# The second attention of a fused block: products from the values' PSUM bank, differences on one engine, and a constant moved into a matmul sum

## The chip, the cores and the metric

The kernel is one program on 8 cores of one Trainium2 chip. Two cores share a batch entry of 512 tokens, and each core produces 256 tokens of the output; nothing is exchanged between cores. The metric is the device time in microseconds (us) of the slowest core. In rows of the profile PE is TensorE's matmuls, PEld its weight loads, DVE is VectorE, ACT ScalarE, POOL GpSimd.

## What is computed

A block of two attentions and a feed-forward network, each with a residual. The network runs after the first attention and again after the second. The stage of interest is the second attention: 16 query heads share 8 key and value heads of width 16, and it mixes heads within one token, not tokens.

```python
n = jnp.sqrt(jnp.sum(x * x, axis=-1, keepdims=True))
x = x / jnp.maximum(n, 1e-06)
p = jnp.einsum('...d,ed->...e', x, R)
feats = jnp.concatenate([jnp.sin(p), jnp.cos(p)], axis=-1) / math.sqrt(F)
# qp, kp = feats of rotated q and k; k and v repeated to 16 heads
kv = jnp.einsum('bhsf,bhsd->bsfd', kp, v)
out = jnp.einsum('bhsf,bsfd->bhsd', qp, kv)
return out.reshape(b, s, HID) @ Wo.T + bo
```

Since sin a sin b + cos a cos b is cos(a - b), the weight of a query head h and a key head k is a sum over 8 features of cos(p_q - p_k), that is 8 - 2 times the sum of sin squared of half the difference, up to the constant factor.

## The kernel before

Tensors have 128 partitions. In this stage a partition is a token, and a core's 256 tokens are two tiles t. The order of all work is written by hand: each engine has its own list (`@block.sync`, `gpsimd`, `scalar`, `vector`, `tensor`), and lists meet only in semaphores.

The stage runs as follows. TensorE projects queries, keys and values, then multiplies rotated queries and keys with the random matrix (`random_features`, L1370 to L1377, signals `p_ready`). Between these it computes the values, `values_b(0)` ahead of the last features and `values_b(1)` (L1366, L1400) after the last part of the other tile's up projection. The values of both tiles lie in one PSUM bank, `V_OUT`. "The other tile" is a third tile of 128 tokens (`0o`, `1o`) of the network before this stage; its `hidden_rest` on VectorE (L343) feeds `ffn_down("0o")` on TensorE (L1401), and `keep_busy` (L1080) issues filler matmuls behind it.

VectorE scales the features and takes their fraction (L981 to L988, `phases`). `differences` (L300, L303) subtracts each key head's phase from each query head's: 512 elements per half tile. VectorE makes three halves, GpSimd the fourth (L497). ScalarE takes the sine and the square of each half (L664, L670), copies the values from PSUM to SBUF with a factor -2/8 (`v_b`, L677), and GpSimd adds their bias (L501). `mixes` (L998) sums the squares over 8 features into weights, and `mixes_ready` (L1004) adds the constant -4. `products` (L289, L292) multiplies the 16 x n weights with n value heads of 16: VectorE takes key heads 0, 1, 4 and 5, GpSimd 2, 3, 6 and 7 and adds the products of heads 6 and 7 (`pair_sum`, L494), in both tiles.

TensorE sums the products over key heads with a permutation matrix `by_place` as the moving operand (L1413), seven terms for each tile t and column group g, into the banks `SUMS[t][g]`, and signals `otr_ready`. VectorE and ScalarE spread the sums (L1042, L690), TensorE adds the residual (L1419), contracts (L1429, with `C_PLACE`), and the output projection and the last network follow. For the residual of the other tile VectorE adds the down projection and `xbias` (L1033, `x2_oth`), then GpSimd the output bias (L510, `xb2`), and L1419 waits for that.

Of the kernel before, what the change touches and what calls it, by code (L numbers as in the profile page):

```python
# [24 lines left out]
P = 128  # L25
# [73 lines left out]
def shape_constants(half):  # L99
# [15 lines left out]
    c[:, C_PLACE:C_PLACE + HD] = place  # L115
    c[:, C_PLACE + 3 * HD:C_PLACE + 4 * HD] = place
# [35 lines left out]
def hybrid_block(nc, x, wqkv, wout, wb, wo, up_q, dn_q, lora, cols, rows, table, table2, out):  # L152
    with ExitStack() as ctx:
# [76 lines left out]
        v_bias = sb("v_bias", [P, P])  # L230
        xout = xn[:, 2:4, :]

        s = {}
        for n in ("ident_in table_in x_in0 x_in1 x_in2 qkv_in0 qkv_in1 vec_in row_in lora_in up_in dn_in out_in wb_in wo_in table2_in moved_in0 moved_in1 "
                  "y_out0 y_out1 lora_hi lora_lo bias_r sel_r slopes_neg exps_small exps decay_ready qkv_hi qkv_lo "
                  "out_hi out_lo wb_hi wb_lo wo_hi wo_lo scale_ps ab_ps scaled dequantised up_hi up_lo dn_hi dn_lo v_zero r_block "
                  "ln_chain eps_set variances sd_ready k_proj q_proj qT_ready kT_ready v_proj v_ready k_tr k_dec q_dec mask_act mask_pool u_ready state_chain "
                  "scores_ready probs_ready pv_done o_ready o_hi o_lo attn_out xb0 xb1 xb2 xb3 scores_moved probs_pool x1_ready x2_ready x2_oth "
                  "qk_b v_b_proj v_b rope_parts rope_pool q_sq squares_ready p_ready v_bias v_moved norm_chain norm_sq norm_root phase_chain phase_ready diff_dve diff_pool sin_ready sq_sin "
                  "mix_sums mix_ready prod_dve prod_pool prod_pair otr_ready spread_dve spread_act mixed_ready mixed_hi mixed_lo attn_b_out y_ready").split():  # L240
            s[n] = ctx.enter_context(nc.semaphore(n))
# [47 lines left out]
        def products(e, t, k0, k1):  # L289
# [4 lines left out]
                                   v_b[:, t, :].rearrange("p (k d) -> p k d", k=HKV)[:, k0:k1].unsqueeze(2).broadcast_to([P, n, H, HD]),  # L294
# [90 lines left out]
        def _(pool):  # L385
# [88 lines left out]
            bias_to(1, xbias[:, 2:3, :], xn[:, 3:4, :], W_BDN)  # L474
            pool.wait_ge(s["wo_hi"], 1)
# [9 lines left out]
            def pool_products(i):  # L485
                pool.wait_ge(s["v_b"], 1)
                pool.wait_ge(s["mix_ready"], i + 1)
                products(pool, i // 2, *K_POOL[i % 2]).then_inc(s["prod_pool"], 1)

            def pair_sum(t):  # L490

                pool.wait_ge(s["prod_pool"], 2 * t + 2)
                pair = prod[t][:, (HKV - 2) * D:].rearrange("p (k c) -> p k c", k=2)
                pool.tensor_tensor(pair[:, 0], pair[:, 0], pair[:, 1], ALU.add).then_inc(s["prod_pair"], 1)  # L494
# [7 lines left out]
            pool_products(0)  # L502
            pool_products(1)
            pair_sum(0)
            pool_products(2)
            pool_products(3)
            pair_sum(1)

            pool.wait_ge(s["x2_oth"], 1)
            pool.tensor_tensor(xres[:, 0, :], x2[:, 2, :], row[:, W_BO:W_BO + D], ALU.add).then_inc(s["xb2"], 1)  # L510

        @block.scalar
        def _(act):
# [75 lines left out]
            act.activation(v_bias[:], row[:, W_BVB:W_BVB + P], ACT.Copy, scale=-2.0 / NE).then_inc(s["v_bias"], 1)  # L589
# [66 lines left out]
            def sines(i):  # L656

                t, half = i // 2, i % 2
                if i == 3:
                    act.wait_ge(s["diff_pool"], 1)  # L660
                else:
                    act.wait_ge(s["diff_dve"], i + 1)
# [14 lines left out]
            act.activation(v_b[:], V_OUT[:, 0:2 * P].rearrange("p (t c) -> p t c", t=2), ACT.Copy, scale=-2.0 / NE).then_inc(s["v_moved"], 1)  # L677
# [8 lines left out]
            act.wait_ge(s["mix_ready"], 4)  # L686
# [16 lines left out]
        def _(dve):  # L703
# [296 lines left out]
            def mixes_ready(t, half):  # L1000

                k0, k1 = K_HALVES[half]
                dve.wait_ge(s["mix_sums"], 2 * t + half + 1)
                dve.tensor_scalar(mix_of(t, k0, k1), mix_of(t, k0, k1), float(-NE // 2), None, ALU.add).then_inc(s["mix_ready"], 1)  # L1004

            def mixed_products(t, half):
                dve.wait_ge(s["v_b"], 1)
                dve.wait_ge(s["mix_ready"], 2 * t + half + 1)
                products(dve, t, *K_DVE[half]).then_inc(s["prod_dve"], 1)
# [17 lines left out]
            mixed_products(1, 0)  # L1027
            mixes_ready(1, 1)
            mixed_products(1, 1)

            dve.wait_ge(s["xb1"], 2)
            dve.wait_ge(s["down_done0o"], 1)
            dve.tensor_tensor(x2[:, 2, :], T[0][:, 0:D], xbias[:, 2, :], ALU.add).then_inc(s["x2_oth"], 1)  # L1033

            for g, t, h0, c0, c1 in ((0, 0, 0, 0, HD), (0, 1, 0, 0, HG), (0, 1, 0, HG, HD), (1, 1, SPREAD_ACT, 0, HD)):
# [3 lines left out]
                if g:  # L1039
# [4 lines left out]
                                  head_mask[:, h0:HG].unsqueeze(1).unsqueeze(3).broadcast_to([P, nc_, nh, HG]), ALU.mult).then_inc(s["spread_dve"], 1)  # L1044
            for kt in range(KT):
# [18 lines left out]
        def _(pe):  # L1064
# [46 lines left out]
            def tok(ps, a_hi, a_lo, cols_, w_hi, w_lo, c0, c1):  # L1111

                for kt in range(KT):
                    ins = three(ps, (a_hi[:, kt, cols_], a_lo[:, kt, cols_]),
                                (w_hi[:, kt, c0:c1], w_lo[:, kt, c0:c1]), kt == 0, kt == KT - 1)
# [288 lines left out]
            for t in range(2):  # L1404

                for half in range(2):
                    for sem, n, ks in (("prod_dve", 2 * t + half + 1, range(*K_DVE[half])),
                                       ("prod_pair", t + 1, (HKV - 2,)) if half else ("prod_pool", 2 * t + 1, range(*K_POOL[half]))):
                        pe.wait_ge(s[sem], n)
                        for g in range(KT):  # L1410
                            for k in ks:
                                c0 = k * D + g * P
                                ins = pe.matmul(SUMS[t][g][:, 0:P], prod[t][:, c0:c0 + P], by_place, start=k == 0, stop=k == HKV - 2)  # L1413
                            if k == HKV - 2:
                                ins.then_inc(s["otr_ready"], 1)

            pe.wait_ge(s["xb2"], 2)
# [99 lines left out]
```

## Time and profile before

| quantity | value |
|---|---|
| median of 3 runs | 118.26 us (118.23 to 118.65) |
| the profiled execution | 118.24 us |
| its span on the slowest core (core 5) | 116.4 us |
| spans of the 8 cores | 115.5 to 116.4 us |
| busy: TensorE, VectorE, ScalarE, GpSimd | 102.7, 78.5, 57.6, 55.8 us |

The span runs from the first to the last instruction of a core. Busy times are averages over stages with different limits, so the rows further down are read by stage. In a timeline row stand the start in us from the span's start, the us it lasts, engine, line, operation, output and inputs, the shapes and the count; a bracket gives the idle time before it and what released it. Ends of matmuls are modelled.

### The profile page before, as it was taken

Reading aid. Unit: us, or ns where it says so; the run is one execution under the profiler, and the core shown is the slowest. Engines: PE = TensorE matmul, PEld = TensorE weight load, DVE = VectorE, ACT = ScalarE, POOL = GpSimd, SP = SyncE. Lnnn points to the kernel's source line nnn. Section 1 sums busy time; section 2 is a strip of 40 time slices with the busy share of each in tenths; the row PEclk is TensorE's granted clock in tenths of the full one; section 3 lists DMA queues with packets and bytes.
Section 4 is the critical chain, followed back from the end, with each engine's and each line's share of the span. In section 5 each row is a group of like instructions: output and inputs, shape, how many; then the busy total and the mean of one; then the engine's idle time right before and its main releaser. Section 6 shows DMA issues by size and latency. Waiting matters only on the chain.

```text
span 116.4 us, 2155 instructions; the slowest of 8 cores (115.5 to 116.4 us)
## 1 busy us (share of the span) xinstructions
PE 102.7 (88%) x834; PEld 85.9 (74%) x834; DVE 78.5 (67%) x178; ACT 57.6 (49%) x125; POOL 55.8 (48%) x50
## 2 busy tenths in 40 slices
PE   0945999999979998799999999997687999999990
PEld 0313986995416755389999999996676969799990
DVE  0598264959999779975667753589999656744311
ACT  5134799999933474485332143259903535223200
POOL 7019900962927999797991401506696700000000
PEclk9996579999999999999999999999999999999999
DMA  2999999981000200000000100000000000000011
GB/s 55 236 277 297 315 255 277 319 293 41 3 0 0 82 14 0 0 0 6 0 0 0 45 0 6 0 0 0 0 6 3 3 0 6 0 0 0 0 45 45
DMA packets 2762, 7.65 MB, mean 66 GB/s; under 512 B 448, under 2 KB 1088, under 8 KB 2496
## 3 DMA queue, kind: packets, MB, share of 16 engines
q1 hardware_dynamic: 2608, 7.45, 22.0%
q8 instruction: 6, 0.10, 0.4%
q10 hardware_dynamic: 144, 0.07, 0.2%
q14 instruction: 4, 0.03, 0.1%
HBM read 7.12 MB, written 0.26 MB: 63 GB/s over the span
## 4 chain that ended last, share of the span: by engine, by line
PE 69%; DVE 22%; DMA 4%; issue 2%; ACT 1%; SPq 0%; DVEq 0%
PE bank L1068 9%; PE bank L1070 9%; PE bank L1069 9%; PE bank L1226 5%; DMA xin<-x 4%; PE bank L1108 3%; PE bank L1179 3%; PE bank L1413 3%; DVE v_pad L303 3%; PE bank L1083 2%; DVE rs_t L711 2%; PE bank L1077 2%; DVE xn L730 2%; PE bank L1124 2%; PE bank L1244 2%
## 5 line engine op out<-in xcount | busy, mean ns | idle before, releaser
L1068 PE MATMUL bank<-dn_hi,h_hi 128*128 128x256 f32 x40 | 11.5, 288 | 1.8 <-DVE h_lows L343 1.8
L1226 PE MATMUL bank<-q_heads,kT 128*128 128x512 f32 x24 | 12.1, 605 | 0.8 <-DVE attending L276 0.8
L631 ACT ACTIVATE h_hi<-bank 128x512 fp32r<-128x512 f32 x10 | 6.0, 600 | 10.8 <-PE bank L1070 9.0
L1069 PE MATMUL bank<-dn_hi,h_lows 128*128 128x256 f32 x40 | 11.3, 282 | 0.0
L343 DVE SCALAR_TENSOR_TENSOR h_lows<-bank,h_hi 128x512 fp32r<-128x512 f32 x10 | 6.8, 687 | 6.6 <-ACT h_hi L631 6.6
L1070 PE MATMUL bank<-dn_lo,h_hi 128*128 128x256 f32 x40 | 11.2, 281 | 0.0
L1068 PE MATMUL bank<-xT_hi,up_hi 128*128 128x256 f32 (+1 forms) x36 | 10.1, 280 | 0.0
L1070 PE MATMUL bank<-xT_lo,up_hi 128*128 128x256 f32 (+1 forms) x36 | 10.0, 278 | 0.0
L1069 PE MATMUL bank<-xT_hi,up_lo 128*128 128x256 f32 (+1 forms) x36 | 10.0, 278 | 0.0
L409 POOL TENSOR_TENSOR decay<-decay,cst 128x1024 f32<-128x1024 f32 x2 | 4.8, 2394 | 8.9 <-ACT decay L554 8.9
L1068 PEld LDWEIGHTS bank<-dn_hi,h_hi 128*128 128x128 f32 x40 | 7.5, 188 | 2.0 <-DVE h_lows L343 2.0
L1077 PE MATMUL bank<-cst,xn 128*128 128x128 f32 x22 | 4.6, 317 | 3.8 <-DVE xn L730 3.8
L1077 PEld LDWEIGHTS bank<-cst,xn 128*128 128x128 f32 x22 | 2.5, 152 | 7.1 <-DVE xn L730 4.1
L1070 PEld LDWEIGHTS bank<-dn_lo,h_hi 128*128 128x128 f32 x40 | 7.6, 189 | 0.0
L1069 PEld LDWEIGHTS bank<-dn_hi,h_lows 128*128 128x128 f32 x40 | 7.5, 188 | 0.0
L391 POOL TENSOR_TENSOR wb_lo<-wb_f,wb_hi 128x256 fp32r<-128x256 f32 x6 | 4.3, 736 | 5.9 <-ACT wb_hi L530 5.8
L1069 PEld LDWEIGHTS bank<-xT_hi,up_lo 128*128 128x128 f32 x36 | 6.8, 189 | 0.1
L1068 PEld LDWEIGHTS bank<-xT_hi,up_hi 128*128 128x128 f32 x36 | 6.8, 189 | 0.1
L1070 PEld LDWEIGHTS bank<-xT_lo,up_hi 128*128 128x128 f32 x36 | 6.8, 189 | 0.0
L1226 PEld LDWEIGHTS bank<-q_heads,kT 128*128 128x128 f32 x24 | 3.9, 189 | 3.4 <-issue 3.1
L690 ACT ACTIVATE v_pad<-bank,cst 128x128 f32<-128x128 f32 x11 | 3.1, 379 | 6.1 <-DVE up_f L1004 4.9
L517 ACT ACTIVATE rs_t<-mv,eps 128x2 f32<-128x2 f32 (+1 forms) x6 | 1.8, 296 | 8.5 <-DVE mv L744 4.3
(206 smaller groups left out, 325.2 us busy)
## 6 DMA issues: line engine op xcount, KB each, us to landing
up_f<-up_q SPq DMA_DIRECT2D x1, 1024.0 KB, 12.9
dn_f<-dn_q SPq DMA_DIRECT2D x1, 1024.0 KB, 17.6
wb_f<-wb SPq DMA_DIRECT2D x1, 896.0 KB, 14.0
wb_f<-wqkv SPq DMA_DIRECT2D x2, 384.0 KB, 6.3
attending<-lora SPq DMA_DIRECT2D x1, 768.0 KB, 9.9
row<-rows SPq DMA_DIRECT2D x1, 576.0 KB, 14.0
xin<-x SPq DMA_DIRECT2D x2, 256.0 KB, 3.8
cst<-table SPq DMA_DIRECT2D x1, 372.5 KB, 7.6
```

Source lines behind the costliest of these rows:

```text
L303: return e.tensor_tensor(difference_of(t, k0, k1), phase[:, t, 0:128].rearrange("p (h e) -> p h e", e=NE).unsqueeze(1).broadcast_to([P, n, ...
L343: dve.scalar_tensor_tensor(out=dst, in0=ps, scalar=0.0, in1=low(h_hi[:, ms, cols_]), op0=ALU.max, op1=ALU.subtract).then_inc(s[f"h_lo{k}"], 1)
L391: pool.tensor_tensor(qkv_lo[:, kt, c0:c1], qkv_f[:, kt, c0:c1], low(qkv_hi[:, kt, c0:c1]), ALU.subtract).then_inc(s["qkv_lo"], 1)
L409: pool.tensor_tensor(decay[:, sl, :], decay[:, sl, :], cst[:, C_CAUSAL:C_CAUSAL + P].unsqueeze(1).broadcast_to([P, HG, P]), ALU.mult).then ...
L631: act.activation(h_hi[:, ms, cols_], ps, ACT.Relu).then_inc(s[f"h_hi{k}"], 1)
L1068: pe.matmul(ps, a_hi, b_hi, start=start, stop=False)
L1069: pe.matmul(ps, a_lo, b_hi, start=False, stop=False)
L1070: return pe.matmul(ps, a_hi, b_lo, start=False, stop=stop)
L1077: ins = pe.transpose(features(ps)[:, kt, j * P:(j + 1) * P], xn[:, t, kt * P:(kt + 1) * P], ident)
L1108: ins = pe.matmul(ps, w_hi[:, kt, c0:c0 + P], xT_lo[:, kt, cols_], start=False, stop=last and kt == KT - 1)
L1179: pe.matmul(M[m][:, cols_], w[:, kt, (KT + m) * P:(KT + m + 1) * P], xT_hi[:, kt, cols_], start=half == 0 and kt == 0 and w is qkv_hi, sto ...
L1226: pe.matmul(S[i % 2][:, :], slot_keys(kT[:, g, :], sl), q_heads[:, g, h0:h0 + nh, QSLICE[sl]], start=True, stop=True).then_inc(s["scores_r ...
```

## The change

The weights' constant leaves VectorE: weight times values is now (sum of squares) times values on the elementwise engines, and TensorE adds -4 times the sum of the values of all key heads as one more term of its sum. The factor -2/8 goes into the constant matrix `C_PLACE`. VectorE reduces the values' PSUM bank to their sums (`v_sum`), GpSimd scales and repeats these over 8 heads (`v_less`), and TensorE starts every sum with them. The values' bias becomes a first matmul in `values_b`. VectorE's products read the values from PSUM, GpSimd's from the SBUF copy. VectorE makes all four differences, with `hidden_rest` between the second and the third. In tile 1 GpSimd only has heads 2 and 3, and TensorE sums heads 6 and 7 itself. The residual of the other tile is finished by VectorE behind tile 0's spread; GpSimd adds its output bias early. Three filler matmuls stand ahead of the sums in place of two.

```diff
-    c[:, C_PLACE:C_PLACE + HD] = place
+    c[:, C_PLACE:C_PLACE + HD] = -2.0 / NE * place
...
-        WARM_START, WARM_PHASES, WARM_LAST = 2, 2, 13
+        WARM_START, WARM_PHASES, WARM_LAST = 2, 3, 13
...
-        K_DVE, K_POOL = [(0, 2), (4, 6)], [(2, 4), (6, HKV)]
+        K_DVE, K_POOL = [[(0, 2), (4, 6)], [(0, 2), (4, 6), (6, HKV)]], [[(2, 4), (6, HKV)], [(2, 4)]]
...
+            pool.wait_ge(s["xb1"], 2)
+            pool.tensor_tensor(xbias[:, 2, :], xbias[:, 2, :], row[:, W_BO:W_BO + D], ALU.add).then_inc(s["xb1"], 1)
...
-            pool.wait_ge(s["phase_ready"], 2)
-            differences(pool, 1, *K_HALVES[1]).then_inc(s["diff_pool"], 1)
-
-            pool.wait_ge(s["v_bias"], 1)
+            def pool_products(t, half):
+                pool.wait_ge(s["mix_sums"], 2 * t + half + 1)
+                products(pool, t, *K_POOL[t][half], v_b[:, t, :]).then_inc(s["prod_pool"], 1)
+
+            pool.wait_ge(s["v_sum"], 1)
+            pool.tensor_scalar(v_less[:], v_sum[:].unsqueeze(2).broadcast_to([P, 2, HG, HD]), float(-NE // 2), None, ALU.mult).then_inc(s["v_less"], 1)
             pool.wait_ge(s["v_moved"], 1)
-            pool.tensor_tensor(v_b[:], v_b[:], v_bias[:].unsqueeze(1).broadcast_to([P, 2, P]), ALU.add).then_inc(s["v_b"], 1)
...
-            pool.wait_ge(s["x2_oth"], 1)
-            pool.tensor_tensor(xres[:, 0, :], x2[:, 2, :], row[:, W_BO:W_BO + D], ALU.add).then_inc(s["xb2"], 1)
+            pool_products(0, 0)
+            pool_products(0, 1)
+            pool.wait_ge(s["prod_pool"], 2)
+            pair = prod[0][:, (HKV - 2) * D:].rearrange("p (k c) -> p k c", k=2)
+            pool.tensor_tensor(pair[:, 0], pair[:, 0], pair[:, 1], ALU.add).then_inc(s["prod_pair"], 1)
+            pool_products(1, 0)
...
+            def mixed_products(t, i):
+                dve.wait_ge(s["v_moved"], 1)
+                dve.wait_ge(s["mix_sums"], 2 * t + min(i, 1) + 1)
+                products(dve, t, *K_DVE[t][i], V_OUT[:, t * P:(t + 1) * P]).then_inc(s["prod_dve"], 1)
...
             differ(0, 1)
+            hidden_rest(dve, "0o", 1)
             differ(1, 0)
-            hidden_rest(dve, "0o", 1)
+            differ(1, 1)
+            dve.wait_ge(s["v_moved"], 1)
+            dve.tensor_reduce(v_sum[:], V_OUT[:, 0:2 * P].rearrange("p (t k d) -> p t d k", t=2, k=HKV), AX.X, ALU.add).then_inc(s["v_sum"], 1)
             mixes(0, 0)
-            mixes_ready(0, 0)
+            mixes(0, 1)
             mixed_products(0, 0)
-            mixes(0, 1)
-            mixes_ready(0, 1)
+            mixed_products(0, 1)
             mixes(1, 0)
-            mixed_products(0, 1)
-            mixes_ready(1, 0)
+            mixed_products(1, 0)
             mixes(1, 1)
-            mixed_products(1, 0)
-            mixes_ready(1, 1)
             mixed_products(1, 1)
-
-            dve.wait_ge(s["xb1"], 2)
-            dve.wait_ge(s["down_done0o"], 1)
-            dve.tensor_tensor(x2[:, 2, :], T[0][:, 0:D], xbias[:, 2, :], ALU.add).then_inc(s["x2_oth"], 1)
+            mixed_products(1, 2)
...
+                if t == 0:
+                    dve.wait_ge(s["xb1"], 3)
+                    dve.wait_ge(s["down_done0o"], 1)
+                    dve.tensor_tensor(xres[:, 0, :], T[0][:, 0:D], xbias[:, 2, :], ALU.add).then_inc(s["x2_oth"], 1)
...
-                return tok(V_OUT[:, t * P:(t + 1) * P], xT_hi, xT_lo, tile(t), wb_hi, wb_lo, 6 * P, 7 * P)
+                pe.wait_ge(s["v_bias"], 1)
+                pe.matmul(V_OUT[:, t * P:(t + 1) * P], cst[:, C_BLOCK:C_BLOCK + P], v_bias[:], start=True, stop=False)
+                return tok(V_OUT[:, t * P:(t + 1) * P], xT_hi, xT_lo, tile(t), wb_hi, wb_lo, 6 * P, 7 * P, first=False)
...
+                if t == 0:
+                    steps = (("prod_dve", 1, (0, 1)), ("prod_pool", 1, (2, 3)), ("prod_dve", 2, (4, 5)), ("prod_pair", 1, (6,)))
+                else:
+                    steps = (("prod_dve", 3, (0, 1)), ("prod_pool", 3, (2, 3)), ("prod_dve", 4, (4, 5)), ("prod_dve", 5, (6, 7)))
+                pe.wait_ge(s["v_less"], 1)
+                for g in range(KT):
+                    pe.matmul(SUMS[t][g][:, 0:P], v_less[:, t].rearrange("p h d -> p (h d)"), by_place, start=True, stop=False)
+                for step, (sem, n, ks) in enumerate(steps):
+                    pe.wait_ge(s[sem], n)
+                    for g in range(KT):
+                        for k in ks:
...
-            pe.wait_ge(s["xb2"], 2)
+            pe.wait_ge(s["xb2"], 1)
+            pe.wait_ge(s["x2_oth"], 1)
```

## Rows read from the trace of the kernel before

**Rows 1.** Cores: span and mean granted clock.

```profile
core 5: 116.4 us, clock 0.971
```

**Rows 2.** Chain of waits, in time: start, us, engine, output, line.

```profile
87.98 1.24 DVE attending L292
```

**Rows 3.** Busy by stretch: length, PE, PEld, DVE, ACT, POOL, clock, DMA share, GB/s.

```profile
80.00:82.00 2.00, 0.79 (x7) 0.57 (x5) 2.00 (x3) 1.97 (x6) 2.00 (x2) 1.00 0.00 0
...
88.00:90.00 2.00, 1.22 (x11) 1.03 (x10) 1.90 (x4) 0.65 (x3) 1.21 (x2) 1.00 0.01 4
```

**Rows 4.** Groups by line and form, 72 to 100 us: busy us, mean ns.

```profile
L1413 PE MATMUL bank<-cst,attending 128*128 128x128 f32 x28 | 3.4, 278 | 0.8 <-DVE attending L292 0.8
```

**Rows 5.** Timeline of TensorE, 80 to 94 us.

```profile
82.55 0.39 PE L1068 MATMUL bank<-dn_hi,h_hi 128*128 128x256 f32 x1 [1.77 <-DVE h_lows L343]
...
84.53 1.95 PE L1413 MATMUL bank<-cst,decay 128*128 128x128 f32 x16
86.88 1.60 PE L1413 MATMUL bank<-cst,decay 128*128 128x128 f32 x12 [0.40 <-DVE decay L292]
89.26 3.39 PE L1413 MATMUL bank<-cst,attending 128*128 128x128 f32 x28 [0.78 <-DVE attending L292]
92.57 1.13 PE L1419 MATMUL bank<-after,cst 128*128 128x256 f32 x4
93.63 1.08 PE L1429 MATMUL bank<-decay,cst 128*32 128x128 f32 x32
```

**Rows 6.** Timeline of VectorE, 77 to 93 us.

```profile
77.39 0.62 DVE L981 TENSOR_TENSOR dn_f<-bank,rs_y 128x192 f32<-128x192 f32 x2 [0.35 <-PE bank L1375]
...
78.27 0.35 DVE L988 TENSOR_TENSOR dn_f<-dn_f 128x192 f32<-128x192 f32 x1
78.65 0.69 DVE L303 TENSOR_TENSOR v_pad<-dn_f 128x512 f32<-128x512 f32 x1
79.26 0.35 DVE L988 TENSOR_TENSOR dn_f<-dn_f 128x192 f32<-128x192 f32 x1
79.53 2.37 DVE L303 TENSOR_TENSOR v_pad<-dn_f 128x512 f32<-128x512 f32 x2
81.82 0.68 DVE L343 SCALAR_TENSOR_TENSOR h_lows<-bank,h_hi 128x512 fp32r<-128x512 f32 x1
82.42 0.67 DVE L998 TENSOR_REDUCE up_f<-v_pad 128x64 f32<-128x512 f32 x1
...
83.42 0.69 DVE L292 TENSOR_TENSOR decay<-up_f,after 128x512 f32<-128x512 f32 x1
...
85.60 1.23 DVE L292 TENSOR_TENSOR decay<-up_f,after 128x512 f32<-128x512 f32 x1
...
92.47 1.29 DVE L1042 TENSOR_TENSOR decay<-bank,cst 128x512 f32<-128x512 f32 x2 [0.89 <-PE bank L1413]
```

**Rows 7.** Timeline of GpSimd, 79 to 93 us.

```profile
79.69 1.66 POOL L303 TENSOR_TENSOR v_pad<-dn_f 128x512 f32<-128x512 f32 x1 [4.67 <-DVE dn_f L988]
...
85.22 1.05 POOL L292 TENSOR_TENSOR decay<-up_f,after 128x512 f32<-128x512 f32 x1 [0.20 <-DVE up_f L1004]
...
91.79 0.73 POOL L510 TENSOR_TENSOR after<-after,row 128x256 f32<-128x256 f32 x1
```

**Rows 8.** Timelines of VectorE and GpSimd, 38 to 43 us.

```profile
39.09 0.69 DVE L796 TENSOR_TENSOR dn_f<-dn_f,bank 128x512 f32<-128x512 f32 x1
...
38.72 3.77 POOL L440 TENSOR_TENSOR up_lo<-up_f,up_hi 128x512 fp32r<-128x512 f32 x3
```

**Rows 9.** Timeline of VectorE at 27 us; line L400: ns min/median/max, starts.

```profile
27.14 0.42 DVE L832 TENSOR_TENSOR attending<-bank,cst 128x256 f32<-128x256 f32 x1
...
L400 POOL TENSOR_SCALAR sel_r<-cst x1: 1684/1684/1684, 12.7 to 12.7; 128x1792 fp32r<-128x1792 f32 x1
```

**Rows 10.** Timeline of ScalarE at 81 us.

```profile
81.35 0.63 ACT L670 ACTIVATE v_pad<-v_pad 128x512 f32<-128x512 f32 x1
```

**Rows 11.** Timelines of GpSimd and VectorE, 60 to 64 us.

```profile
60.73 0.74 POOL L430 TENSOR_TENSOR xbias<-xn,row 128x256 f32<-128x256 f32 x1
...
63.60 0.42 DVE L734 TENSOR_TENSOR xT_lo<-bank,xT_hi 128x256 fp32r<-128x256 f32 x1 [0.74 <-ACT xT_hi L640]
```

**Rows 12.** Busy by stretch, early; columns as in rows 3.

```profile
12.00:15.00 3.00, 3.00 (x15) 3.00 (x15) 1.18 (x2) 2.15 (x3) 2.40 (x3) 0.50 0.95 325
```

More of the change, by code:

```diff
@@ L230, in hybrid_block @@
         v_bias = sb("v_bias", [P, P])
+        v_sum, v_less = sb("v_sum", [P, 2, HD]), sb("v_less", [P, 2, HG, HD])
         xout = xn[:, 2:4, :]
@@ L238, in hybrid_block @@
                   "scores_ready probs_ready pv_done o_ready o_hi o_lo attn_out xb0 xb1 xb2 xb3 scores_moved probs_pool x1_ready x2_ready x2_oth "
-                  "qk_b v_b_proj v_b rope_parts rope_pool q_sq squares_ready p_ready v_bias v_moved norm_chain norm_sq norm_root phase_chain phase_ready diff_dve diff_pool sin_ready sq_sin "
-                  "mix_sums mix_ready prod_dve prod_pool prod_pair otr_ready spread_dve spread_act mixed_ready mixed_hi mixed_lo attn_b_out y_ready").split():
+                  "qk_b v_b_proj v_sum v_less rope_parts rope_pool q_sq squares_ready p_ready v_bias v_moved norm_chain norm_sq norm_root phase_chain phase_ready diff_dve sin_ready sq_sin "
+                  "mix_sums prod_dve prod_pool prod_pair otr_ready spread_dve spread_act mixed_ready mixed_hi mixed_lo attn_b_out y_ready").split():
             s[n] = ctx.enter_context(nc.semaphore(n))
@@ L287, in mix_of, with products @@
             return mix[:, t, :].rearrange("p (k h) -> p k h", k=HKV)[:, k0:k1]
-        def products(e, t, k0, k1):
+        def products(e, t, k0, k1, values):
             n = k1 - k0
@@ L293, in products @@
                                    mix_of(t, k0, k1).unsqueeze(3).broadcast_to([P, n, H, HD]),
-                                   v_b[:, t, :].rearrange("p (k d) -> p k d", k=HKV)[:, k0:k1].unsqueeze(2).broadcast_to([P, n, H, HD]),
+                                   values.rearrange("p (k d) -> p k d", k=HKV)[:, k0:k1].unsqueeze(2).broadcast_to([P, n, H, HD]),
                                    ALU.mult)
@@ L588, in _ @@
             act.wait_ge(s["row_in"], 16)
-            act.activation(v_bias[:], row[:, W_BVB:W_BVB + P], ACT.Copy, scale=-2.0 / NE).then_inc(s["v_bias"], 1)
+            act.activation(v_bias[:], row[:, W_BVB:W_BVB + P], ACT.Copy, scale=1.0 / HD).then_inc(s["v_bias"], 1)
             act.wait_ge(s["xb0"], 2)
@@ L658, in sines @@
                 t, half = i // 2, i % 2
[L659 to L662, printed above, removed]
+                act.wait_ge(s["diff_dve"], i + 1)
                 d = difference_of(t, *K_HALVES[half])
@@ L676, in _ @@
             act.wait_ge(s["v_b_proj"], 1)
-            act.activation(v_b[:], V_OUT[:, 0:2 * P].rearrange("p (t c) -> p t c", t=2), ACT.Copy, scale=-2.0 / NE).then_inc(s["v_moved"], 1)
+            act.activation(v_b[:], V_OUT[:, 0:2 * P].rearrange("p (t c) -> p t c", t=2), ACT.Copy).then_inc(s["v_moved"], 1)
             squared_sines(0)
@@ L684, in _ @@
             squared_sines(3)
-            act.wait_ge(s["mix_ready"], 4)
+            act.wait_ge(s["mix_sums"], 4)
             for t, heads in ((0, range(HG)), (1, range(SPREAD_ACT))):
@@ L998, in mixes @@
                 dve.tensor_reduce(mix_of(t, k0, k1), difference_of(t, k0, k1), AX.X, ALU.add).then_inc(s["mix_sums"], 1)
[L1000 to L1009, printed above, removed]
+            def mixed_products(t, i):
+                dve.wait_ge(s["v_moved"], 1)
+                dve.wait_ge(s["mix_sums"], 2 * t + min(i, 1) + 1)
+                products(dve, t, *K_DVE[t][i], V_OUT[:, t * P:(t + 1) * P]).then_inc(s["prod_dve"], 1)
             phases(0)
@@ L1109, in feat_by_low, with tok @@
                 return ins
-            def tok(ps, a_hi, a_lo, cols_, w_hi, w_lo, c0, c1):
+            def tok(ps, a_hi, a_lo, cols_, w_hi, w_lo, c0, c1, first=True):
                 for kt in range(KT):
                     ins = three(ps, (a_hi[:, kt, cols_], a_lo[:, kt, cols_]),
-                                (w_hi[:, kt, c0:c1], w_lo[:, kt, c0:c1]), kt == 0, kt == KT - 1)
+                                (w_hi[:, kt, c0:c1], w_lo[:, kt, c0:c1]), first and kt == 0, kt == KT - 1)
                 return ins
@@ L1404, in _ @@
             for t in range(2):
[L1406 to L1415, printed above, removed]
-            pe.wait_ge(s["xb2"], 2)
+                if t == 0:
[9 more added lines that the diff above has]
+                        for k in ks:
+                            c0 = k * D + g * P
+                            ins = pe.matmul(SUMS[t][g][:, 0:P], prod[t][:, c0:c0 + P], by_place, start=False, stop=step == len(steps) - 1 and k == ks[-1])
+                        if step == len(steps) - 1:
+                            ins.then_inc(s["otr_ready"], 1)
+            pe.wait_ge(s["xb2"], 1)
+            pe.wait_ge(s["x2_oth"], 1)
             for t in range(2):
```

16 lines of the change are left out of this document (1 added, 15 removed).

## The prediction

> **What bounds the kernel now.** I first read the spans of the cores: the slowest took 116.4 us [rows 1], inside an execution of 118.24 us, so 1.84 us lie around the span; the median of the three runs is 118.26 us, 0.02 us away, and I treat the two as one. The chain of waits comes next. In the second attention it runs through VectorE, not TensorE: the last product before tile 1's sums is on it [rows 2]. The busy times by stretch show the same from the other side: TensorE is busy 0.79 of 2 us from 80 to 82 us and 1.22 of 2 us from 88 to 90 us, while VectorE is busy 2.00 and 1.90 [rows 3]. The timeline of TensorE then says where it stands still: 1.77 us ahead of the second half of the other tile's down projection, 0.40 us inside tile 0's sums, 0.78 us ahead of tile 1's [rows 5]. After the sums TensorE's own queue sets the pace, so what counts is when L1419, the first instruction after them, starts: 92.57 us. I follow that one time through the change.
>
> **Why VectorE is late.** Its third difference and the one that GpSimd makes (L303) want SBUF together. VectorE's pair, from 79.53 us, takes 2.37 us and ends at 81.90, 0.55 us after GpSimd's ends at 81.35 [rows 6, 7]; alone one takes 0.69 us [rows 6]. Likewise the product of 85.60 us takes 1.23 us next to GpSimd's of 85.22 to 86.27 us, against 0.69 us at 83.42 [rows 6, 7]. So two instructions, both with two inputs in SBUF, run one after the other. An addition on VectorE with one input in a PSUM bank, at 39.09 us, takes 0.69 us in the middle of three GpSimd instructions of 3.77 us together [rows 8]: it is not held. The Trainium skill says the same (SBUF — State Buffer, Who interferes with whom): the shared ports are an exclusive lock, and a VectorE instruction with at most one input in SBUF, outside the two-port modes, does not take it. The trace agrees on both, and by this rule the new products, with weights in SBUF and values in PSUM, run free of GpSimd.
>
> **The change, up to the first product.** (1) Each tile's values get one more matmul, of 128 columns in f32. That is two records in the trace. Twelve records of L1413 take 1.60 us and 28 take 3.39 us, both after a wait [rows 5], so a record costs (3.39 - 1.60) / 16 = 0.112 us and a matmul 0.22 us. The last record shown ends 0.17 us after the next could start (0.28 long [rows 4], 0.112 apart), so the first one after a wait costs 1.60 - 12 x 0.112 - 0.17 = 0.09 us more. Tile 0's extra matmul stands ahead of the last features, and VectorE waits for these (0.35 us idle at 77.39, released by L1375 [rows 6]), so it delays everything by 0.22 us. The bounds are 0 (if something of it hides) and 0.31 us (with a start of its own); I take 0.22. Tile 1's lies ahead of the down projection, where TensorE waits 1.77 us anyway: nothing.
> (2) VectorE's queue from 78.27 + 0.22 = 78.49 us. The starts in the trace are 0.38 us from phases to difference, 0.61 to the next phases, 0.27 to the next difference [rows 6]. Then, at the spacing of independent instructions of 512 elements, 0.60 us (81.82 to 82.42 [rows 6]): the rest of the other tile's hidden layer, which moved ahead of difference 3, difference 3, and difference 4, which GpSimd no longer makes; with the difference before them that is 4 x 0.60. So the new reduction of the values starts at 82.15 us. Its 256 elements come from PSUM; the nearest row is a multiplication of 256 from PSUM, 0.42 us, which hands over 0.08 us early as the others do [rows 9]: 0.34 us. It reads with a stride, which no row shows; the row above is a reduction of 512 in 0.67 us [rows 6], my upper end. Two reductions of squares (2 x 0.60) follow, since the second moved ahead of the first product, and the first product starts at 83.69 and ends at 84.38 us. The additions of the constant, 0.33 us with their waits between reduction and product (83.09 to 83.42 [rows 6]), are gone from this path. ScalarE keeps up: its second square ended at 81.98 [rows 10], with the shift 82.20, wanted at 83.09.
> The product reads PSUM. I take 0.69 us, as the addition with one such input [rows 8]. The Trainium skill speaks against the change here (VectorE: DVE Perf Modes, The TRN2 errata): its table puts a VectorE instruction from PSUM at a fixed 120 cycles where one from SBUF has 58. An estimate from it is 62 / 0.96 GHz = 0.065 us more for each; with the reduction and the first product that would make the result 117.41 us. The rows show 0.69 us for both kinds, and I go by them.
> (3) TensorE is there in time. The hidden rest starts at 78.49 + 0.38 + 0.61 + 0.27 + 0.60 = 80.35 and is ready at 81.03 us. TensorE stopped at 82.55 - 1.77 = 80.78, plus 0.45 for both extra matmuls 81.23. Its second half with four filler records took 84.53 - 82.55 = 1.98 us [rows 5], plus one more filler matmul 0.22: 83.43 us. GpSimd's scaling of the value sums (v_less) waits for the reduction, 82.57 us. For 256 elements I take its 0.73 us of an addition of 256 [rows 7]; upper bound 1.68 us, its only row of this operation, with 1792 elements [rows 9]. It ends at 83.35, the two v_less matmuls of tile 0 at 83.88 us, and TensorE waits about 0.55 us for the product.
>
> **From the first product on.** TensorE starts at 84.38 + 0.05 = 84.43 us (the 0.05 as from 89.21 to 89.26 [rows 2, 5]), against 84.53 us. From here it does 14 matmuls for tile 0, 2 of v_less and 16 for tile 1 (eight heads of values now, since the last pair is no longer summed on GpSimd): 32 x 0.224 + 0.09 = 7.26 us, so L1419 at 91.69 us. Before, it was 28 matmuls and the two stalls. All else has to be ready: GpSimd's product ends about 83.4 + 1.05 = 84.5 [rows 7], wanted at 85.4; its second and the pair sum at about 86.4, wanted at 87.2; its third by 87.5, wanted at 89.0. VectorE's last product ends near 88.2, wanted at 90.8. So the saved VectorE and GpSimd work is worth nothing beyond this: TensorE is next late, by four added matmuls (0.9 us) on the path.
> L1419 also waited for GpSimd's addition, 91.79 + 0.73 = 92.52 us [rows 7], 0.05 us ahead of it. That instruction is gone; its replacement on VectorE comes after tile 0's spread, about 89.7 us, and the bias is added on GpSimd some 30 us earlier. That early one takes 0.73 us right after 60.73 + 0.74 us, and can hold VectorE for as long at most; VectorE has 0.74 us of idle time ahead of 63.60 us [rows 11]. I take nothing; 0.2 us is a bound that leaves room for a later transfer of the delay.
> L1419 to L1429 was 1.06 us [rows 5], of which 0.09 was the start after that wait: 0.97, so L1429 starts at 92.66 against 93.63 us. The spread by VectorE (L1042) started at 92.47, when group 0's last matmul ended [rows 6]; now two more matmuls come after that one, so it leads by 0.2 us more and stays hidden. **Sum:** 93.63 - 92.66 = 0.97 us less; everything later is TensorE's queue and shifts as it is. 118.24 - 0.97 = 117.27, say 117.3 us.
>
> **Rivals.** *The product is held after all.* If one PSUM input does not free it, the first product (83.69) waits for GpSimd's, which runs from about 83.4 to 84.45, and ends 0.55 us later as at 81.90: 85.00 instead of 84.38 us, 0.62 us lost, 117.9 us. Against it stands the addition at 39.09 us [rows 8]; for it, that no row has this pattern of repeated weights.
> *GpSimd's scaling is late.* At 1.68 us it ends at 84.30; with 0.05, the start and two matmuls TensorE begins products at 84.89, 0.37 us late net of its start: 117.6 us. For: only 0.73 against 1.68 as neighbours. Against: the row of 1.68 has seven times the elements.
> *The clock, the slower side.* TensorE was granted half its clock (0.50) for all of 12 to 15 us, after standing idle early on [rows 12]. If the new wait ahead of the first product brought that back for as long, 1.5 us of work would be lost: 117.3 + 1.5 = 118.8 us. It decides once 0.97 us is lost, that is after 1.9 us at the half. Against: the longer wait of 1.77 us left the clock at 1.00, in both stretches shown [rows 3].
> *More than told.* If tile 0's value matmul hides and nothing else slips: 117.05 us.
> *The matmuls cost what they save.* If TensorE needed, beyond 0.224 us each, a start of 0.09 us at each of the eight waits between groups, the gain falls to 0.3 us: 118.0 us. The 28 records of tile 1, with four such waits, show one start only.
>
> **How the numbers follow.** Forecast 0.62; product held 0.12; scaling late 0.10; clock 0.06; more than told 0.06; starts at each wait 0.04. A measurement of this kernel tells from no change what lies over 0.5%, 0.59 us, so faster means below 117.67 us: the forecast, more than told and half of the late scaling, 0.73. Within: the other half, held and starts, 0.21. Slower: the clock, 0.06. The range goes from 116.95 (more than told, and a tenth) to 118.05 us (product held, and a tenth and a half).
>
> **What would show it.** VectorE: four differences in a row 0.60 us apart, first product ending near 84.4 us at 0.69 us while GpSimd's runs. TensorE: no stall ahead of the second half of the down projection, one of about 0.5 us ahead of the first product, none from there to L1419, near 91.7 us. A first product of 1.2 us, a stall inside the sums, a reduction over 0.67 us, or a granted clock under 1.00 after 80 us would make it wrong.

## The result and the profile after

The median fell from 118.51 us (17 runs of the kernel before) to 117.93 us (17 runs of the changed one): ratio 0.9958, 95% interval 0.9940 to 0.9976, by the ratio about 0.50 us. The forecast was 0.97 us less. Runs in which one die was disturbed are left out of every ratio and mean here.

The device time of a run is the span of its slowest core plus what lies outside that span. The two went opposite ways (means; of the changed kernel its 17 runs, of the kernel before the 24 runs that were taken beside four of the experiments further down: products from SBUF, no bias term, both v_less early, two heads on ScalarE):

| | before | changed | difference |
|---|---|---|---|
| span, mean of all cores | 116.12 | 115.17 | -0.95 us |
| span of the slowest core | 116.74 | 115.72 | -1.02 us |
| outside the span | 1.79 (1.74 to 1.83) | 2.25 (2.19 to 2.32) | +0.46 us |
| device time, mean | 118.53 | 117.98 | -0.55 us |

So the cores' spans got as much shorter as forecast, and nearly half of that came back outside them.

The timeline of TensorE after the change, core 3, the slowest of the profiled execution (columns as in [rows 5]; its L1401 is L1413 of before, L1408 is L1419, L1418 is L1429, L1395 the new v_less matmuls, L1064 fillers):

```profile
80.83 0.28 PE L1051 MATMUL bank<-dn_lo,h_hi 128*128 128x256 f32 x1
80.98 0.39 PE L1049 MATMUL bank<-dn_hi,h_hi 128*128 128x256 f32 x1
...
82.52 0.83 PE L1064 MATMUL bank<-cst 128*128 128x128 f32 x6
83.45 0.71 PE L1395 MATMUL bank<-cst,v_less 128*128 128x128 f32 x4
84.29 3.39 PE L1401 MATMUL bank<-cst,decay 128*128 128x128 f32 x28
87.52 0.61 PE L1395 MATMUL bank<-cst,v_less 128*128 128x128 f32 x4
87.97 3.74 PE L1401 MATMUL bank<-cst,attending 128*128 128x128 f32 x32
91.54 1.03 PE L1408 MATMUL bank<-after,cst 128*128 128x256 f32 x4
92.50 1.08 PE L1418 MATMUL bank<-decay,cst 128*32 128x128 f32 x32
93.70 1.08 PE L1418 MATMUL bank<-v_pad,cst 128*32 128x128 f32 x32
```

The stalls of 0.40 and 0.78 us in [rows 5] are gone, and no bracket is left. The second half of the down projection (80.98 us) starts 0.15 us behind the record before it, so the 1.77 us ahead of it are gone too. One wait stays, without a bracket, since the modelled ends cover it: the four v_less records start at 83.45 us and would be through after 4 x 0.112 us, the first product starts at 84.29 us, so TensorE waits about 0.4 us for it, where the forecast was 0.55. From there to L1408 it is 7.25 us for 32 matmuls; the sum of the forecast was 7.26. VectorE and GpSimd, against [rows 6] and [rows 7]:

```profile
78.76 0.69 DVE L304 TENSOR_TENSOR v_pad<-dn_f 128x512 f32<-128x512 f32 x1
...
79.64 0.69 DVE L304 TENSOR_TENSOR v_pad<-dn_f 128x512 f32<-128x512 f32 x1
80.24 0.68 DVE L344 SCALAR_TENSOR_TENSOR h_lows<-bank,h_hi 128x512 fp32r<-128x512 f32 x1
80.84 1.28 DVE L304 TENSOR_TENSOR v_pad<-dn_f 128x512 f32<-128x512 f32 x2
82.04 0.42 DVE L1001 TENSOR_REDUCE v_sum<-bank 128x32 f32<-128x256 f32 x1
82.37 1.27 DVE L985 TENSOR_REDUCE up_f<-v_pad 128x64 f32<-128x512 f32 x2
83.56 1.28 DVE L293 TENSOR_TENSOR decay<-up_f,bank 128x512 f32<-128x512 f32 x2
...
91.29 1.29 DVE L1019 TENSOR_TENSOR decay<-bank,cst 128x512 f32<-128x512 f32 x2 [1.62 <-PE bank L1401]
92.73 0.82 DVE L1019 TENSOR_TENSOR v_pad<-bank,cst 128x640 f32<-128x640 f32 x1
```

```profile
82.55 0.85 POOL L493 TENSOR_SCALAR v_less<-v_sum 128x256 f32<-128x256 f32 x1 [7.63 <-DVE v_sum L1001]
83.48 2.07 POOL L293 TENSOR_TENSOR decay<-up_f,after 128x512 f32<-128x512 f32 x2
```

The two products of VectorE from 83.56 us take 1.28 us together while GpSimd's two take 2.07 us: neither waits for the other.

Cores come to this stage at different times (the third group of squared norms starts between 73.59 and 74.55 us in the changed kernel). I therefore read two stretches inside a core, which agree within 0.03 us over all eight cores of one kernel, but for one core of the version without the bias term. Stretch A goes from the third group of squared norms (the last L1363, L1344 after) to the residual matmuls behind the sums (L1419, L1408). Stretch B goes from there to the fillers behind the output projection.

| kernel | A | B | A + B | outside the span |
|---|---|---|---|---|
| before | 17.91 | 4.79 | 22.70 | 1.79 us |
| changed | 16.99 | 4.87 | 21.86 | 2.25 us |
| before, new order only | 17.72 | 4.80 | 22.52 | 1.79 us |
| changed, products from SBUF | 18.00 | 4.88 | 22.88 | 2.27 us |
| changed, no bias term | 16.77 | 4.87 | 21.64 | 2.27 us |
| changed, both v_less early | 16.60 | 4.88 | 21.48 | 2.24 us |
| changed, two heads on ScalarE | 16.99 | 4.77 | 21.76 | 2.24 us |
| changed, values split | 16.66 | 4.87 | 21.53 | 2.34 us |
| changed, one memset more on GpSimd | 16.99 | 4.87 | 21.86 | 1.85 us |
| all four moves | 15.82 | 5.12 | 20.94 | 1.84 us |

### The profile page after: what moved, and what is told of

The parts are those of the page before. It is cut to its first block, busy times and chain, and to the rows that moved or that the text cites. A ratio compares the mean times of both kernels' runs of the same rounds, so it can differ in the third digit from the quotient of the medians.

```text
span 115.7 us, 2186 instructions; the slowest of 8 cores (114.5 to 115.7 us)
## 1 busy us (share of the span) xinstructions
PE 104.6 (90%) x852; PEld 87.8 (76%) x852; DVE 75.7 (65%) x177; ACT 57.5 (50%) x125; POOL 50.6 (44%) x47
## 4 chain that ended last, share of the span: by engine, by line
PE 73%; DVE 14%; DMA 6%; issue 2%; ACT 2%; SPq 1%; DVEq 0%
PE bank L1049 9%; PE bank L1051 9%; PE bank L1050 9%; DMA wb_f<-wqkv 6%; PE bank L1401 6%; PE bank L1207 5%; PE bank L1160 3%; PE bank L1089 3%; PE bank L1064 3%; DVE v_pad L304 2%; PE bank L1105 2%; PE bank L1225 2%; PE bank L1084 2%; DVE rs_t L698 2%; PE bank L1281 2%
## 5 line engine op out<-in xcount | busy, mean ns | idle before, releaser
L1064 PE MATMUL bank<-v_pad 128*128 128x512 f32 x4 | 3.7, 1074 | 2.6 <-POOL v_pad L388 2.6
L721 DVE TENSOR_TENSOR xT_lo<-bank,xT_hi 128x512 fp32r<-128x512 f32 (+1 forms) x6 | 3.8, 644 | 3.4 <-ACT xT_hi L526 2.0
L1058 PE MATMUL bank<-cst,xn 128*128 128x128 f32 x22 | 4.0, 290 | 2.1 <-DVE xn L717 2.1
```

The lines of the kernel that those rows point to most:

```text
L721: dve.tensor_tensor(xT_lo[:, :, dst], ps, low(xT_hi[:, :, dst]), ALU.subtract).then_inc(s[f"lo{k}"], 1)
L1058: ins = pe.transpose(features(ps)[:, kt, j * P:(j + 1) * P], xn[:, t, kt * P:(kt + 1) * P], ident)
L1064: pe.matmul(ps[:, 0:operand.shape[1]], operand[:, 0:P], operand, start=True, stop=True)
```

## The experiments

**The order of VectorE's queue alone.** The kernel before, with only this of the change:

```diff
             differ(0, 1)
+            hidden_rest(dve, "0o", 1)
             differ(1, 0)
-            hidden_rest(dve, "0o", 1)
+            differ(1, 1)
```

> The kernel before with one part of the change: all four differences on VectorE, the hidden rest of the other tile between the second and the third. Everything else stays as before (constant added by VectorE, values from SBUF, pair sums on GpSimd). From the third group of squared norms to the residual matmuls (L1419) it was 17.90 us. Theory (the turns that the two engines took at the differences cost about 0.5 us of VectorE's queue, and the chain through VectorE's products carries that to the end of the sums): 17.4 us. Rival (the products' turns with GpSimd take it back): 17.8 to 17.9 us. The time outside the span (device time less the slowest core's span) was 1.79 us before and 2.25 us changed in every run; if this part brought that growth it is 2.25 here, otherwise 1.79.

Median 118.20 us, ratio 0.9976 (0.9953 to 1.0000). A fell by 0.19 us, to 17.72: between the two theories, nearer to the rival. Timelines of TensorE and VectorE of that kernel, core 4:

```profile
84.27 2.08 PE L1408 MATMUL bank<-cst,decay 128*128 128x128 f32 x16 [0.97 <-DVE decay L292]
86.99 1.60 PE L1408 MATMUL bank<-cst,decay 128*128 128x128 f32 x12 [0.64 <-DVE decay L292]
89.37 3.39 PE L1408 MATMUL bank<-cst,attending 128*128 128x128 f32 x28 [0.78 <-DVE attending L292]
```

```profile
81.02 1.57 DVE L303 TENSOR_TENSOR v_pad<-dn_f 128x512 f32<-128x512 f32 x2
...
85.70 1.23 DVE L292 TENSOR_TENSOR decay<-up_f,after 128x512 f32<-128x512 f32 x1
```

TensorE has its first product 0.55 us earlier, counted from the third group of squared norms, and waits more around it (0.97 us ahead of it, then 0.64 in place of 0.40 us, and 0.78 us as before). Part of the gain is lost at once: the differences at 81.02 us take 1.57 us for two, as GpSimd adds the values' bias from 80.71 to 81.44 us. The order alone brings 0.2 us of the 0.9 in A; the rest needs the other parts of the change. No run separates them all: what the additions of the constant, gone from VectorE's list, bring by themselves is not measured.

**VectorE's products from SBUF.** The changed kernel with

```diff
-                products(dve, t, *K_DVE[t][i], V_OUT[:, t * P:(t + 1) * P]).then_inc(s["prod_dve"], 1)
+                products(dve, t, *K_DVE[t][i], v_b[:, t, :]).then_inc(s["prod_dve"], 1)
```

> The changed kernel with VectorE's products reading the SBUF copy of the values, as GpSimd's do, in place of their PSUM bank. Theory (two inputs in SBUF make VectorE and GpSimd take turns): the first product, which overlaps GpSimd's, takes about 1.2 us in place of 0.69, the sums start 0.5 to 0.7 us later, from the third group of squared norms to L1408 17.5 to 17.7 us against 16.99, and the kernel loses 0.5 to 0.7 us, most of what the change brought. Rival (the PSUM operand is worth nothing, the gain is from the shorter queue alone): products stay at 0.69 us and 16.99 us.

Median 118.94 us, ratio to the kernel before 1.0025 (1.0003 to 1.0047). Timelines of VectorE, TensorE and GpSimd, core 1:

```profile
84.36 2.98 DVE L293 TENSOR_TENSOR decay<-up_f,after 128x512 f32<-128x512 f32 x2
...
90.32 1.29 DVE L293 TENSOR_TENSOR attending<-up_f,after 128x512 f32<-128x512 f32 x2
```

```profile
85.94 3.39 PE L1401 MATMUL bank<-cst,decay 128*128 128x128 f32 x28 [0.97 <-DVE decay L293]
```

```profile
84.28 2.52 POOL L293 TENSOR_TENSOR decay<-up_f,after 128x512 f32<-128x512 f32 x2
```

The two products take 2.98 us instead of 1.28, and A grows by 1.01 us, more than the 0.5 to 0.7 expected and more than the whole change brought. Without this one operand the changed kernel is no better than the kernel before (A 18.00 against 17.91 us). The rule of the Trainium skill on the lock (SBUF — State Buffer, Who interferes with whom) holds here on both sides: 2.98 us with both inputs in SBUF, 1.28 us with one. The Trainium skill's other rule (VectorE: DVE Perf Modes, The TRN2 errata), 62 cycles more for an instruction from PSUM, does not show: 1.28 us for two from PSUM against 1.29 us for two from SBUF of this kernel where GpSimd is quiet (at 90.32 us). Each is 0.69 us with the next 0.60 us behind it.

**One matmul on the way to VectorE.** The changed kernel without the two bias matmuls of `values_b`; it leaves the values' bias out of the result:

> The changed kernel without the values' bias matmuls in both tiles; the bias of the values is left out of the computation. Theory (tile 0's bias matmul delays the last features and so all behind it by one matmul): from the third group of squared norms to L1408 16.77 us against 16.99, 0.2 us off the time. Rival (it hides in TensorE's wait for the rotated keys): 16.99 us, unchanged.

A is 16.77 us, 0.22 us less, as the theory had it. The device time did not follow: 118.46 us, 0.9985 (0.9943 to 1.0028). Five of 72 core spans lay over 1 us above their median, and none of 136 in the changed kernel. The profiled execution has one of them, core 1. Its busy times by stretch (columns as in [rows 3]):

```profile
74.00:76.00 2.00, 2.00 (x21) 2.00 (x20) 1.64 (x6) 0.98 (x3) 0.56 (x1) 1.00 0.00 0
76.00:78.00 2.00, 2.00 (x16) 2.00 (x15) 1.58 (x8) 0.80 (x2) 0.00 (x0) 0.71 0.00 0
78.00:80.00 2.00, 2.00 (x11) 2.00 (x10) 1.80 (x5) 0.71 (x2) 0.00 (x0) 0.50 0.00 0
80.00:82.00 2.00, 2.00 (x11) 2.00 (x11) 2.00 (x4) 1.83 (x4) 0.00 (x0) 0.50 0.00 0
82.00:84.00 2.00, 2.00 (x12) 2.00 (x12) 2.00 (x5) 1.94 (x4) 1.69 (x2) 0.58 0.00 0
```

The granted clock goes to half (0.50, the level of 1.2 GHz) for most of 8 us, though TensorE is busy all the time; just before it did matmuls of 8 and of 64 columns between those of 128:

```profile
74.21 0.56 PE L1344 MATMUL bank<-cst,dn_f 128*128 128x8 f32 x4
...
75.78 1.05 PE L1356 MATMUL bank<-r_block,up_f 128*128 128x64 f32 x8
```

That costs this core 2.02 us of A. The clock is not behind all five long spans: two of them had a mean granted clock of 1.00. Whether the missing matmuls are the cause is not shown either: only one such core was traced, and the three versions with memsets below, which have these matmuls, show 8 of 184 spans over 1 us above their medians, on another chip.

**TensorE's queue inside the sums.** The changed kernel with both tiles' v_less matmuls ahead of the first product:

```diff
+            pe.wait_ge(s["v_less"], 1)
+            for t in range(2):
+                for g in range(KT):
+                    pe.matmul(SUMS[t][g][:, 0:P], v_less[:, t].rearrange("p h d -> p (h d)"), by_place, start=True, stop=False)
             for t in range(2):
...
-                pe.wait_ge(s["v_less"], 1)
-                for g in range(KT):
-                    pe.matmul(SUMS[t][g][:, 0:P], v_less[:, t].rearrange("p h d -> p (h d)"), by_place, start=True, stop=False)
```

> The changed kernel with one edit: TensorE issues the two v_less matmuls of tile 1 together with those of tile 0, ahead of the first product, where it waits for VectorE. Measured inside a core from the start of the third group of squared norms (the last L1344) to the start of the residual matmuls behind the sums (L1408): 17.90 us before, 16.99 us changed. Theory (TensorE's queue is what is late from the first product on): two matmuls of 0.22 us leave that queue and the first product starts about 0.15 us later because TensorE is busy with them, so 16.7 us, and 0.3 us off the kernel's time. Rival (VectorE's or GpSimd's products are late inside the sums): 17.0 to 17.15 us, no gain.

Median 117.49 us, ratio 0.9905 (0.9862 to 0.9948). TensorE's timeline, core 7:

```profile
83.54 1.16 PE L1390 MATMUL bank<-cst,v_less 128*128 128x128 f32 x8
84.53 3.29 PE L1402 MATMUL bank<-cst,decay 128*128 128x128 f32 x28
87.66 3.73 PE L1402 MATMUL bank<-cst,attending 128*128 128x128 f32 x32
91.23 1.03 PE L1409 MATMUL bank<-after,cst 128*128 128x256 f32 x4
```

A is 16.60 us. Counted from the third group of squared norms the sums of products start 0.15 us later (9.90 against 9.75 us), as expected, and take 0.54 us less: two matmuls, and 0.09 us more, as much as the start after a wait, since TensorE now comes to the first product almost without a pause. The rival is out: from the first product on the pace is TensorE's.

**Behind the last sum.** `SPREAD_ACT = 2` in place of 3:

> The changed kernel with two heads of tile 1's spread on ScalarE in place of three (VectorE does six). From L1408 to the first filler behind the output projection (the last L1064 group) it is 4.80 us before and 4.88 us changed. Theory (behind the last sum the row ScalarE's spread, then VectorE's, then L1418's second half sets the pace, not TensorE's queue as the prediction had it): ScalarE ends 0.25 us earlier, VectorE starts at once behind its own queue, 0.13 us longer, so 4.75 to 4.80 us. Rival (TensorE's queue sets the pace there and something else took the time): 4.88 us or more.

B went from 4.87 to 4.77 us; TensorE's rows of the next stage, core 0:

```profile
92.65 1.08 PE L1418 MATMUL bank<-decay,cst 128*32 128x128 f32 x32
93.75 1.08 PE L1418 MATMUL bank<-v_pad,cst 128*32 128x128 f32 x32
```

The halves of L1418 are 1.10 us apart instead of 1.20. In the kernel before they are 1.02 us apart, from 93.63 us in [rows 5] to the second half on the same core:

```profile
94.65 1.08 PE L1429 MATMUL bank<-v_pad,cst 128*32 128x128 f32 x32
```

So a part of the forecast gain was lost to ScalarE's and VectorE's spreads. In the changed kernel (core 3) ScalarE's third spread ends at 92.62 us, VectorE's starts at 92.73 and ends at 93.55, and the second half of L1418 starts at 93.70 us, where TensorE's own queue would have allowed 93.52:

```profile
91.74 0.88 ACT L677 ACTIVATE v_pad<-bank,cst 128x128 f32<-128x128 f32 x3 [1.79 <-PE bank L1401]
```

The device time cannot show it: 117.99 us, 0.9961 (0.9937 to 0.9985).

**Values split around the last features.**

```diff
-            values_b(0)
+            pe.wait_ge(s["v_bias"], 1)
+            pe.matmul(V_OUT[:, 0:P], cst[:, C_BLOCK:C_BLOCK + P], v_bias[:], start=True, stop=False)
+            values_half(0, 0)
             random_features(2, (q_cos, q_sin), "rope_parts", 6).then_inc(s["p_ready"], 1)
+            values_half(0, 1)
```

> The changed kernel with tile 0's values split: bias and first half ahead of the last features, second half behind them. Theory (TensorE is what VectorE waits for at its first scaling of features; the last features could start when the rotated keys are ready, 0.35 us earlier): from the third group of squared norms to the residual matmuls 16.65 us against 16.99. Rival (VectorE's chain of norms is nearly as late): 16.85 us or more.

Median 117.65 us, ratio 0.9942 (0.9905 to 0.9980). A is 16.66 us, 0.33 us less: the last features had waited for TensorE's own values, not for the rotated keys.

**The time outside the span.** The first candidate was the length of TensorE's list.

> The kernel before with nine filler matmuls (18 records, as many as the change adds to TensorE's list) at the very end of TensorE's list, where only the last output addition and transfer are waited for. Theory (the time outside the span grows by steps with the length of TensorE's program, 834 to 852 records): outside the span 2.25 us in place of 1.79, the spans as before, so about 0.4 us slower. Rival (the growth is from another part of the change): 1.79 us, no change.

Outside lay 1.81 us: not the 18 records. (The device time was 119.11 us, 1.0053 with 1.0018 to 1.0087, in spans alone; A and B were those of the kernel before to 0.03 us. Where that time went stays open.) What then fitted was the count of GpSimd instructions: 50, 49 and 49 in the kernels with 1.8 us, 47 in the others. The changed kernel with three memsets of 128x1 at the end of GpSimd's list:

> The changed kernel with three memsets of 128x1 at the very end of GpSimd's list, where nothing waits for them. It has 50 GpSimd instructions in the trace then, as the kernel before has; the changed one has 47. Outside the span lay 1.79 us before (50), 1.79 us with 49, 1.84 us with 49, and 2.25 us in all versions with 47; the queue of instruction fetches q14 shows 4 packets in the first three and 3 in the others. Theory (the time outside the span depends on where GpSimd's program ends against the pieces in which it is fetched): 4 packets in q14, 1.8 us outside the span, the spans as in the changed kernel, so 117.5 us against 117.93. Rival (the growth came from another part of the change that those versions also undid): 2.25 us and 117.9 us.

With one:

> As the last, with one memset (48 GpSimd instructions). Theory: 1.8 us outside the span if the boundary lies at or below 48, otherwise 2.25 us with 3 packets in q14; the packets and the time go together in either case. Rival (they are not tied): one without the other.

With one in the middle:

> The changed kernel with one memset of 128x1 in the middle of GpSimd's list, behind its addition for the second half of the residual (about 75 us), where it idles for 7 us. The same memset at the end of the list took the time outside the span from 2.25 to 1.85 us. Theory (the length of GpSimd's list counts, not what its last instruction is): 1.85 us here too. Rival (the last instruction counts, or when it ends): 2.25 us. Spans and the stretches inside as in the changed kernel: 16.99 us from the third group of squared norms to the residual matmuls.

Outside lay 1.82, 1.85 and 1.85 us, in single runs between 1.77 and 1.94, and A was 16.99 us in all three. So neither what GpSimd does last nor when it ends counts. What fits all fourteen kernels is the number of instructions that the profile counts in its list: 47 in those with 2.24 us or more, 48 to 50 in those with 1.85 us or less. The packets of instruction fetches are not tied to it: 3 in the last two. The pages of the changed kernel and of that with one memset at the end:

```profile
q14 instruction: 3, 0.02, 0.1%
```

```profile
PE 104.1 (89%) x852; PEld 87.5 (75%) x852; DVE 77.5 (66%) x177; ACT 57.4 (49%) x125; POOL 50.8 (44%) x48
```

The device times were 118.25, 118.41 and 118.50 us at ratios 0.9953, 0.9957 and 0.9943, each about plus or minus 0.4%, against 0.9958 without a memset. So they don't show that a memset gives device time back. The slowest core's span was only 0.73, 0.53 and 0.65 us shorter than that of the kernel before on the same chip, against 1.02 us on the first: these spans fell short by 0.29 to 0.49 us, about what the memsets took from the time outside. A and B didn't grow; with one memset, at the end or in the middle, the cores of the profiled execution reached the third group of squared norms at 74.4 and 74.6 us on average, against 74.2 us without. Whether that is the chip, on which the changed kernel did not run without a memset, or time that only moved from outside the span to inside it, stays open.

**All four moves.** Early v_less, two heads on ScalarE, split values, and GpSimd with heads 6 and 7 of tile 1 and their sum again:

> The changed kernel with four further edits: both tiles' v_less matmuls ahead of the first product (measured alone 0.39 us less); two heads of tile 1's spread on ScalarE (0.11 us less); tile 0's values split so that only the bias and the first half stand ahead of the last features (the features start when the rotated keys are there, about 0.35 us earlier); GpSimd takes key heads 6 and 7 of tile 1 again and sums them, which takes two matmuls out of the sums. Theory (TensorE's queue sets the pace from the first product on): from the third group of squared norms to the residual matmuls 16.99 - 0.39 - 0.35 - 0.45 = 15.8 us, to the first filler behind the output projection 20.6 us against 22.70 before. Rival (with the two matmuls gone the pair sum on GpSimd comes last): 16.2 us and more. Device time about 116.9 us.

Median 116.63 us, ratio 0.9856 (0.9834 to 0.9879), and 49 GpSimd instructions, so 1.84 us outside. A is 15.82 us as expected, A + B 20.94 instead of 20.6 (core 5):

```profile
92.94 1.08 PE L1430 MATMUL bank<-v_pad,cst 128*32 128x128 f32 x32 [0.36 <-DVE v_pad L1022]
```

The gain of the sums meets VectorE's spread, which TensorE now waits for. With three heads on ScalarE again:

> The version with all four moves, but with three heads of tile 1's spread on ScalarE again. With two heads the stretch from the residual matmuls to the first filler behind the output projection was 5.12 us, since the sums' last step has one matmul for a column group now and VectorE's spread (0.96 us for six heads) comes last. Theory (VectorE's queue sets the pace there, ScalarE has slack): 0.13 us less, 4.99 us, and 15.82 us to the residual matmuls unchanged; device time 116.5 us. Rival (ScalarE's third head comes last): 5.1 us or more.

A is 15.82 us, B 5.25: the rival was right. VectorE's spread may not start before ScalarE's last one has ended (core 7):

```profile
91.11 0.89 ACT L681 ACTIVATE v_pad<-bank,cst 128x128 f32<-128x128 f32 x3 [0.89 <-PE bank L1413]
```

```profile
92.47 0.82 DVE L1022 TENSOR_TENSOR v_pad<-bank,cst 128x640 f32<-128x640 f32 x1 [0.29 <-issue]
```

ScalarE ends at 92.00 us and VectorE starts 0.48 us later, on every core. With two heads it is 0.47 us, in the changed kernel only 0.10 us; what holds VectorE for these 0.4 us more the profile doesn't show. Median 117.07 us, 0.9880 (0.9818 to 0.9942).

## Why the prediction failed, step by step

- **"1.84 us lie around the span", and the sum "118.24 - 0.97".** This is the step that failed. It took the time outside the span for a constant. It rose by 0.46 us, to 2.25 us, and this alone turns 0.97 into 0.5 us. The time outside goes with GpSimd's list, 47 against 48 or more instructions; by what mechanism is not shown, nor that a longer list gives the device time back. No row of the trace of before says it, but the edit took three instructions from that list and I only asked what they cost inside.
- **The base of the same sum.** 118.24 us was one run; the median of 17 is 118.51. Of the 0.66 us between 117.27 us forecast and 117.93 us measured, 0.27 us are this and say nothing about the change.
- **"it ... stays hidden" (the spread behind the sums).** Missed by 0.14 us. The first half of L1418 was on time: 17.95 us from the third group of squared norms, where the sum gives 17.99. The second half came 1.20 us later, not 1.02. The sum followed VectorE's two instructions on column group 0, not the row ScalarE, VectorE, TensorE on group 1, which starts at the very last sum.
- **The turns of the two engines**: right, and stronger than priced. The rival "the product is held" is refuted for the PSUM operand; the copy in SBUF costs 1.01 us of A, where that rival had 0.62. Its 117.9 us lies next to the measured 117.93, but by coincidence: the first product took 0.69 us and was not held.
- **"The matmuls cost what they save"**: refuted, with 7.25 us measured for the 32 matmuls against 7.26 in the sum.
- **Sizes**: the extra matmul 0.22 us (0.22 measured), v_less on GpSimd 0.73 (0.85, covered), the reduction 0.42 (0.42, its stride costs nothing), the first product's end 84.38 (84.25 us, on a core 0.12 us ahead), A 17.02 (16.99).
- **GpSimd's early addition**: taken for nothing, and it is. VectorE's normalisation beside it takes 0.92 us, but 0.28 us of idle time are left behind it.
- **Clock rival**: not in the changed kernel, where the granted clock is 1.00 from 80 to 90 us on all eight cores. But what stood against it, that the wait of 1.77 us left the clock at 1.00, holds for only four of the cores, among them the one that was read. On cores 0, 2, 6 and 7 of the same trace of before the granted clock fell to 0.50, the level of 1.2 GHz, within 1.6 us of the end of that wait. TensorE's timeline and the busy times of core 2:

```profile
81.65 0.38 PE L1068 MATMUL bank<-dn_hi,h_hi 128*128 128x256 f32 x1 [1.78 <-DVE h_lows L343]
...
84.95 3.51 PE L1413 MATMUL bank<-cst,decay 128*128 128x128 f32 x28
```

```profile
82.00:84.00 2.00, 2.00 (x12) 2.00 (x11) 1.83 (x5) 1.47 (x3) 1.44 (x1) 0.50 0.00 0
```

It cost nothing there: A is 17.90 to 17.92 us on all eight cores, since the slower matmuls only filled the stalls in which TensorE waited for VectorE.

Inside the span the count comes out: A + B fell by 0.84 us of the forecast 0.97, the mean span over the runs by 0.95, that of the two profiled executions by 0.80. The 0.1 us between the first two lies ahead of or behind the stretches and is not explained.

## What to carry to other kernels

Where VectorE and GpSimd work side by side, look for operands of VectorE that still lie in PSUM: one operand was worth 1 us here, more than a better order. Read which engine is next late before counting freed time: four matmuls added to TensorE's list cost 0.9 us by the count of 0.224 us each, and moving two of them into its idle time gave 0.39. Compare device time and spans separately: a gain inside the span can be lost outside it. And read more than the slowest core before you say what a wait does to the clock.

## What the runs showed that I had not expected

- The time outside the span was 2.24 to 2.34 us with 47 GpSimd instructions and 1.79 to 1.85 us with 48 to 50; one memset of 128x1, at the end of the list or in the middle, makes this difference. Device time was not shown to follow it.
- TensorE's clock fell to half for most of 8 us in the middle of a kernel while it was busy all the time, in a version with two matmuls fewer.
- In the kernel before it fell to half on four of eight cores behind one wait of 1.77 us, and this cost nothing, as TensorE was not what was late there.
